# Feed-forward on x1 without its norm: the scale behind the ReLU, the bias as six bf16 rows

## The chip, the cores and the metric

One Trainium2 chip, all 8 cores. Each batch row of the input (4 of them) is shared by two cores, and each core computes 256 of its 512 tokens (with keys and values for all 512). The metric is the device time of the slowest core in microseconds.

## The reference

A pre-norm transformer block on x of shape (4, 512, 128). The norm has no weights.

```python
x = x + attn(layernorm(x), Wqa, Wqb, Wkva, Wkvb, Wout, bout)      # 16 heads of 8, 4 key heads, causal, rotary
x = x + ffn(layernorm(x), wi, bi, wo, bo, lora_A, lora_B, gate_w, gate_b)

# ffn, 8 experts with rank 16, top 2, hidden size 512
logits = h @ gate_w.T + gate_b
scores = softmax(logits); top_v, top_i = top_k(scores, 2); val_sum = top_v.sum(-1)
for e in range(8):
    gate = (top_i == e).sum(-1) * val_sum
    inter = h @ wi.T + bi + (h @ lora_A[e].T) @ lora_B[e].T
    out += gate * (relu(inter) @ wo.T + bo)
```

Only the two chosen experts count for a token, both with the same factor `val_sum`. So a core computes relu for the first and for the second choice, adds the two, multiplies by `wo` once and scales by `gate`.

## The kernel before

It is written by hand, engine by engine, in one block with semaphores; each engine runs its list in order. A core holds its 256 queries as QT = 2 tiles of 128 tokens and its keys as 4 tiles. PSUM has 8 banks of 512 f32 columns. An f32 matmul is two passes on PE.

Stages on the slowest core: loading, statistics, queries and keys up to about 13.8 us; attention to 34 us, in four groups of four heads: PE makes scores, DVE takes the row maximum (`max_unit`, L609, 12 of them), POOL (for the last group DVE) splits it in three bf16 parts, PE transposes these into `q_max_t`, PE makes the scores anew with the maximum subtracted (`exp_unit`), ScalarE takes the exponential (L406), PE multiplies by the values (`weigh_values`, L899). The order of the units on PE is written out by hand (L956 to L1013). One PSUM bank, `A_BANK`, is written for each transposed set of queries and for the output transposes in turn; `A_USES` gives the turns and `a_read` counts its readers. `keep_warm` (L917) is a bf16 matmul of ones into an unused bank.

After attention (L1015 to L1074) each of the two token tiles goes through: transpose of the last heads (L1019), division on DVE (L615, L620), transpose of `att` (L1023), copy (L443), matmul by the centred output weights (L1029) and by the plain ones (L1032), DVE's add of the centred residual (`x1_centred`, L693), bn_stats (L697), variance, POOL's power -0.5 (`rstd2`, L294), and in parallel the transpose of `x1_centred` and the matmul by lora_A and gate_w (L1040). Then `xn2` = centred x1 times `rstd2` (L710), its transpose (L1044), copy (L449) and the matmul by `wi` (L1056). DVE computes logits (L729), the places of the experts by comparing all pairs (L734 to L743), and `u`: the low-rank values times "this expert is my choice" (L750 for the first choice, L757 for second less first). PE transposes `u` (L1049), ScalarE copies, and PE adds the low-rank product to the same bank (L1064). ScalarE writes relu(value + bi) for the first choice (L468), PE adds the difference, DVE takes the second as max(value, -bi) plus the first (L783); max(v, -bi) + bi is relu(v + bi), and the missing bi is in `out_const` = 2 bo + (sum of wo times bi) (L660, from four matmuls at L967). At last `wo` (L1071), scale and residual (L789), and two stores.

On DVE ahead of the output transposes `centre(k)` (L625) makes `wout_centred` and the centred residual.

## Time and profile before

| | us |
|---|---|
| median of 3 runs | 52.47 (52.36 to 52.64) |
| profiled execution, whole | 52.25 |
| its span on the slowest core (core 2) | 50.3 |
| spans of the 8 cores | 49.4 to 50.3 |
| busy PE / DVE / ACT / POOL | 44.7 / 34.9 / 24.2 / 10.7 |

The span runs from the first to the last instruction of a core. What lies around it (1.95 us here) isn't in the trace. The durations in rows include an instruction's latency, so that two that follow each other may overlap in the rows; the step from start to start is what one costs in a full queue.

### The profile page before, as it was taken

How to read it: one execution, taken by the hardware profiler on the slowest of the kernel's cores; microseconds unless marked ns; L12 is line 12 of the kernel's file. 1: busy time of each engine (PE TensorE's matmuls, PEld its weight loads, DVE VectorE, ACT ScalarE, POOL GpSimd, SP SyncE). 2: the span in 40 equal slices, each digit the busy share in tenths (PEclk: the TensorE clock that was granted, in tenths of full speed). 3: DMA queues.
4: the chain of work that ended last, by engine and by line, in shares of the span. 5: the costliest groups of instructions: out<-in, count | busy, mean ns of one | idle time of the engine just before them, and what ended most of it. 6: DMA issues, size and time to landing. Idle time of an engine off the chain costs nothing.

```text
span 50.3 us, 1276 instructions; the slowest of 8 cores (49.4 to 50.3 us)
## 1 busy us (share of the span) xinstructions
PE 44.7 (89%) x489; PEld 28.1 (56%) x492; DVE 34.9 (69%) x113; ACT 24.2 (48%) x54; POOL 10.7 (21%) x38
## 2 busy tenths in 40 slices
PE   3999999999899877999999979999999799999900
PEld 1325457444458624646845837564565468789800
DVE  3208934796999999999999959244086997639140
ACT  0651430274994204994884699943330614960000
POOL 3982291034000174272330000000005000000000
PEclk9999999999999999999999999999999999999999
DMA  0299597300000000000000000000000000000002
GB/s 0 81 281 102 149 281 212 92 4 0 0 0 0 13 0 0 0 7 0 13 0 0 0 0 13 0 0 0 0 0 0 0 7 13 0 0 0 0 20 84
DMA packets 1126, 1.73 MB, mean 34 GB/s; under 512 B 128, under 2 KB 992, under 8 KB 1120
## 3 DMA queue, kind: packets, MB, share of 16 engines
q1 hardware_dynamic: 720, 1.39, 12.5%
q10 hardware_dynamic: 400, 0.26, 1.6%
q8 instruction: 4, 0.07, 0.5%
q14 instruction: 2, 0.02, 0.1%
HBM read 1.51 MB, written 0.13 MB: 33 GB/s over the span
## 4 chain that ended last, share of the span: by engine, by line
PE 58%; DVE 31%; issue 4%; ACT 1%; DVEq 1%
DVE neg_max L609 25%; PE ps L917 20%; PE ps L1064 7%; PE ps L899 5%; PE ps L1056 4%; PE ps L1071 3%; PE ps L936 2%; PE ps L924 2%; PE ps L873 2%; PE ps L809 2%; PE ps L1040 1%; PE ps L1029 1%; DVE q_max_t L649 1%; PE ps L1049 1%; PE ps L943 1%
## 5 line engine op out<-in xcount | busy, mean ns | idle before, releaser
L609 DVE TENSOR_REDUCE neg_max<-ps 128x2 f32<-128x1024 f32 (+1 forms) x12 | 14.0, 1218 | 0.0
L917 PE MATMUL ps<-const-bfloat16-1.0 128*128 128x512 bf16 x39 | 12.8, 444 | 1.1 <-PEq L1140 0.8
L406 ACT ACTIVATE probs<-ps 128x1024 f32<-128x1024 f32 (+1 forms) x12 | 10.3, 884 | 2.8 <-PE ps L884 2.7
L917 PEld LDWEIGHTS ps<-const-bfloat16-1.0 128*128 128x128 bf16 x42 | 4.3, 112 | 4.7 <-issue 2.6
L899 PE MATMUL ps<-probs,v_aug 128*32 128x256 f32 (+3 forms) x128 | 6.4, 307 | 0.0
L856 PE MATMUL ps<-k_t,q_t 64*128 64x256 bf16 (+1 forms) x32 | 4.7, 327 | 0.2
L294 POOL TENSOR_TENSOR rstd<-ve,neg_half 128x4 f32<-128x4 f32 (+1 forms) x2 | 1.8, 904 | 14.1 <-DVE ve L703 12.2
L873 PE MATMUL ps<-q_max_t,k_t 64*128 64x256 bf16 (+3 forms) x64 | 4.1, 233 | 0.4 <-ACT q_max_t L397 0.3
L809 PE MATMUL ps<-ident_b,q_parts 128*128 128x128 bf16 x32 | 3.1, 220 | 0.8 <-DVE q_parts L674 0.4
L1064 PE MATMUL ps<-u_t,wbig 128*128 128x256 f32 x16 | 3.8, 381 | 0.0
L809 PEld LDWEIGHTS ps<-ident_b,q_parts 128*128 128x128 bf16 x32 | 1.8, 97 | 3.0 <-issue 2.7
L899 PEld LDWEIGHTS ps<-probs,v_aug 128*32 128x32 f32 x128 | 2.9, 108 | 1.0 <-ACT probs L406 0.3
L873 PEld LDWEIGHTS ps<-q_max_t,k_t 64*128 64x128 bf16 x64 | 2.0, 94 | 2.2 <-DVE q_max_t L649 1.0
L1064 PEld LDWEIGHTS ps<-u_t,wbig 128*128 128x128 f32 x16 | 2.9, 190 | 0.5 <-ACT u_t L459 0.2
L397 ACT ACTIVATE q_t<-ps 128x512 bf16<-128x512 bf16 (+1 forms) x5 | 2.5, 516 | 1.4 <-PE ps L809 1.4
L861 PE MATMUL ps<-mask_b,ident_b 64*128 64x64 bf16 (+1 forms) x24 | 2.9, 198 | 0.0
L884 PE MATMUL ps<-mask_t,ident_b 64*128 64x128 bf16 (+1 forms) x20 | 2.9, 206 | 0.0
L884 PE MATMUL ps<-mask_t,swap_b 64*128 64x128 bf16 (+1 forms) x20 | 2.8, 206 | 0.0
L861 PEld LDWEIGHTS ps<-mask_b,swap_b 64*128 64x128 bf16 x24 | 2.3, 94 | 1.0
L861 PE MATMUL ps<-mask_b,swap_b 64*128 64x64 bf16 (+1 forms) x24 | 2.8, 198 | 0.0
L485 DVE BATCH_NORM_STATS2 st<-x_sb 128x6 f32<-128x128 f32 x4 | 1.0, 281 | 2.3 <-DMA x_sb<-x 2.3
L783 DVE SCALAR_TENSOR_TENSOR hid<-ps,neg_bi,relu 128x256 f32<-128x256 f32 x4 | 1.8, 484 | 1.2 <-ACT relu L468 1.2
(150 smaller groups left out, 76.9 us busy)
## 6 DMA issues: line engine op xcount, KB each, us to landing
wbig<-w_big SPq DMA_DIRECT2D x1, 902.0 KB, 8.7
x_sb<-x SPq DMA_DIRECT2D x2, 128.0 KB, 3.3
row_sb<-rows SPq DMA_DIRECT2D x1, 132.0 KB, 8.6
wa<-w_a ACTq DMA_DIRECT2D x1, 96.0 KB, 3.3
tab<-tables ACTq DMA_DIRECT2D x1, 92.0 KB, 3.6
y<-y_sb SPq DMA_DIRECT2D x1, 64.0 KB, 1.6
y<-y_sb ACTq DMA_DIRECT2D x1, 64.0 KB, 1.6
```

Of the source, the lines that this page charges most:

```text
L397: nc.scalar.activation(out[:, g, :, :].rearrange("p b (t q) -> p b t q", t=QT)[:, :, t * i:t * (i + 1), :], bank(A_BANK).bitcast(BF16).rea ...
L406: nc.scalar.activation(probs[:, g % 2, :, BANK * k:BANK * k + n], score_banks("exp", g, k)[:, :, 0:n], ACT.Exp, scale=SCALE).then_inc(exp_ ...
L609: nc.vector.tensor_reduce(out, src, AX.X, ALU.max, negate=True).then_inc(max_read, 1)
L809: last = nc.tensor.transpose(out[:, b * QN + t * P:b * QN + (t + 1) * P], q_parts[:, h:h + 2, :].rearrange("p h r -> p (h r)"), ident_b[:, :])
L856: nc.tensor.matmul(out[:, i, at * n:(at + 1) * n], q_t[rows_of_array(i), g, b, t * P:(t + 1) * P], k_t[rows_of_array(i), g // 2, 0:n], sta ...
L861: last = nc.tensor.matmul(blocks[:, i, :, 4 * t + 3 * high, :], place(i, high), mask_b[rows_of_array(i), i:i + 1, :].to_broadcast([HALF, l ...
L873: nc.tensor.matmul(out[:, i, col:col + QN - j * HALF], k_t[rows_of_array(i), g // 2, j * P:(j + 1) * P], q_max_t[rows_of_array(i), g, b, j ...
L884: last = nc.tensor.matmul(own, place(i, high), mask_t[rows_of_array(i), i:i + 1, :].to_broadcast([HALF, len(cols), HALF]), start=False, st ...
L899: last = nc.tensor.matmul(pv_ps[32 * h:32 * h + 32, j * HALF:QN], v_aug[:, j, 2 * (g // 2) + i, g % 2, :], probs[:, g % 2, i, col:col + QN ...
L917: nc.tensor.matmul(bank(warm_bank)[:, 0:cols], ones, one_rows[:, 0:cols], start=True, stop=True)
L1056: nc.tensor.matmul(bank(HID_BANK + c)[:, 0:QN], wi_t[:, c, :], xn2_t[:, :], start=True, stop=False, skip_group_check=True)
L1064: nc.tensor.matmul(bank(HID_BANK + c)[:, 0:QN], lb_t[:, c, :], u_t[:, k, :], start=False, stop=True, skip_group_check=True).then_inc(lora_ ...
```

## The change

Centring and scaling by `rstd2` are taken out of the way from x1 to the hidden layer. The centring moves into the weights: one 128x128 matrix `centre` = identity - 1/128 is multiplied on PE with `wi` and with lora_A and gate_w (in place of the `const_ps` matmuls), and ScalarE copies `wi_centred` and `la_gate_centred`. The scale moves behind the ReLU, which allows it since rstd is positive: relu(rstd v + bi) = rstd relu(v + bi std). So the bias needs the deviation of each token as factor: both `bi` and `std2` = `ve2` * `rstd2` are split in three bf16 parts by POOL, and six products of parts (TERMS = 6) are added by four matmuls with six rows, `bi_rows` by `std_rows`. The final factor is `gate_scaled` = gate * `rstd2`; `out_const` is only 2 bo and is made on POOL.

x1 itself: `x_bias` is added by a matmul with the identity into the same PSUM bank as the product with `wout`; DVE takes the statistics from PSUM, ScalarE copies x1. Routing: `low_t` holds the low-rank inputs with tokens as columns (one matmul of 256 columns), the choice alone is transposed (bf16, `chosen`), and DVE multiplies the two from PSUM into `u_t`.

```diff
-A_USES = [..., ("q_max", 3), ("out", 0)]
+A_USES = [..., ("q_max", 3), ("bias", 0), ("out", 0)]
...
+            def split_deviation():
+                by_token = lambda a, n: a[:, :].rearrange("p (t o) -> p t o", o=1).to_broadcast([P, QT, n])
+                pool.wait_ge(rstd2_done, 1)
+                nc.gpsimd.tensor_tensor(std2[:, :], ve2[:, :], rstd2[:, :], ALU.mult).then_inc(std_split, 1)
+                pool.wait_ge(std_split, 1)
+                nc.gpsimd.tensor_copy(std_parts[:, :, 0:4:3], by_token(std2, 2)).then_inc(std_split, 1)
+                pool.wait_ge(std_split, 2)
+                nc.gpsimd.tensor_tensor(std_rest[:, :], std2[:, :], std_parts[:, :, 0], ALU.subtract).then_inc(std_split, 1)
+                nc.gpsimd.tensor_copy(std_parts[:, :, 5], std2[:, :]).then_inc(std_split, 1)
+                pool.wait_ge(std_split, 4)
+                nc.gpsimd.tensor_copy(std_parts[:, :, 1:5:3], by_token(std_rest, 2)).then_inc(std_split, 1)
+                pool.wait_ge(std_split, 5)
+                nc.gpsimd.tensor_tensor(std_parts[:, :, 2], std_rest[:, :], std_parts[:, :, 1], ALU.subtract).then_inc(std_split, 1)
...
+                if g == 2:
+                    split_bias()
+                    nc.gpsimd.tensor_scalar(out_const[:, :], bo_row, 2.0, None, ALU.mult).then_inc(const_done, 1)
...
+            act.wait_ge(centred_full, 1)
+            nc.scalar.activation(wi_centred[:, :], bank(CENTRED_BANK), ACT.Copy).then_inc(centred_copied, 1)
+            act.wait_ge(centred_full, 2)
+            nc.scalar.activation(la_gate_centred[:, :], bank(CENTRED_BANK)[:, 0:P + NE], ACT.Copy).then_inc(centred_copied, 1)
...
+                act.wait_ge(bn2_done, t + 1)
+                nc.scalar.activation(x1[:, t, :], bank(X1_BANK[t])[:, 0:E], ACT.Copy).then_inc(x1_done, 1)
...
-            for t in range(QT):
-                act.wait_ge(xn2t_full, t + 1)
-                nc.scalar.activation(xn2_t[:, t * P:(t + 1) * P], bank(XN2_BANK[t])[:, 0:P], ACT.Copy).then_inc(xn2t_done, 1)
...
+            act.wait_ge(low_full, 1)
+            nc.scalar.activation(low_t[:, :], bank(LOW_BANK)[:, 0:QN], ACT.Copy).then_inc(low_done, 1)
+            act.wait_ge(std_full, 1)
+            nc.scalar.activation(std_rows[:, :], bank(STD_BANK).bitcast(BF16)[0:TERMS, 0:QN], ACT.Copy).then_inc(std_copied, 1)
...
-                    if g == 1 and k == 1:
-                        dve.wait_ge(row_in, 16)
-                        dve.wait_ge(const_full, 1)
-                        nc.vector.scalar_tensor_tensor(out=out_const[:, :], in0=bo_row, scalar=2.0, in1=const_ps,
...
-            nc.vector.tensor_scalar(neg_bi[:, :], bi, -1.0, None, ALU.mult)
-            for k in range(4):
-                centre(k)
+            dve.wait_ge(a_full, a_place("bias", 0)[0] + 1)
+            nc.vector.tensor_copy(bi_rows[:, :], bank(A_BANK).bitcast(BF16)[0:TERMS, 0:F]).then_inc(a_read, 1)
...
-                nc.vector.tensor_tensor(x1_centred[:, t, :], bank(CENTRED_BANK[t])[:, 0:E], x_bias_centred[:, t, :], ALU.add)\
...
+                dve.wait_ge(x1_full, t + 1)
+                nc.vector.bn_stats(st2[:, t, :], bank(X1_BANK[t])[:, 0:E]).then_inc(bn2_done, 1)
...
-                nc.vector.tensor_scalar(xn2[:, t, :], x1_centred[:, t, :], rstd2[:, t:t + 1], None, ALU.mult).then_inc(xn2_done, 1)
...
+                dve.wait_ge(chosen_full, k + 1)
+                dve.wait_ge(low_done, 1)
+                nc.vector.tensor_tensor(u_t[:, k, :], low_t[:, :], bank(CHOSEN_BANK[k]).bitcast(BF16)[:, 0:QN], ALU.mult).then_inc(ut_done, 1)
...
+            pe.wait_ge(centre_done, 1)
+            nc.tensor.matmul(bank(CENTRED_BANK), centre[:, :], wbig[:, 0:F], start=True, stop=True).then_inc(centred_full, 1)
```

`split_bias` does to `bi` what `split_deviation` does to `std2`, in four operations. The new order on PE shows at two places, with line numbers of each kernel. First the end of attention, before, where `probs,v_aug` is the unit of group 3 and key tile 0 and `ident_f,o_sb` the output transposes:

```order
L884 MATMUL ps<-mask_t,ident_b 128x128
L899 MATMUL ps<-probs,v_aug 32x256 [waits exp_done]
L899 MATMUL ps<-probs,v_aug 32x256 x3
L909 MATMUL ps<-ident_f,o_sb 128x128 [waits o_copied,a_read]
L909 MATMUL ps<-ident_f,o_sb 128x128
```

And after:

```order
L880 MATMUL ps<-mask_t,ident_b 128x128
L1008 MATMUL ps<-ident_b,bi_parts 6x128 [waits bi_split,a_read]
L1008 MATMUL ps<-ident_b,bi_parts 6x128 x3
L895 MATMUL ps<-probs,v_aug 32x256 [waits exp_done]
L895 MATMUL ps<-probs,v_aug 32x256 x3
L905 MATMUL ps<-ident_f,o_sb 128x128 [waits o_copied,a_read]
L905 MATMUL ps<-ident_f,o_sb 128x128
```

Four transposes of the bias parts stand ahead of the unit, and the output transposes now wait for DVE's copy of them, since both use `A_BANK`. Second PE's list from the transposes of centred x1 to the first low-rank matmul (`u_t,wbig`), before:

```order
L1036 MATMUL ps<-ident_f,x_centred 128x128 [waits centred_done] x2
L917 MATMUL ps<-const-bfloat16-1.0 128x512
L1040 MATMUL ps<-wbig,x_t 128x136 [waits x1t_done] x2
L917 MATMUL ps<-const-bfloat16-1.0 128x512 x4
L1044 MATMUL ps<-ident_f,xn 128x128 [waits xn2_done] x2
L1056 MATMUL ps<-xn_t,wbig 128x256 [waits xn2t_done]
L1056 MATMUL ps<-xn_t,wbig 128x256
L1049 MATMUL ps<-ident_f,u 128x128 [waits u_done]
L1049 MATMUL ps<-ident_f,u 128x128
L1056 MATMUL ps<-xn_t,wbig 128x256 x2
L1064 MATMUL ps<-u_t,wbig 128x256 [waits ut_done]
```

And after, from the logits on:

```order
L1040 MATMUL ps<-la_gate_centred,x_t 128x8 [waits x1t_done] x2
L1046 MATMUL ps<-x_t,wi_centred 128x256 x2
L1058 MATMUL ps<-x_t,la_gate_centred 128x256
L1046 MATMUL ps<-x_t,wi_centred 128x256
L1062 MATMUL ps<-ident_b,std_parts 6x128 [waits std_split]
L1062 MATMUL ps<-ident_b,std_parts 6x128
L1046 MATMUL ps<-x_t,wi_centred 128x256
L1052 MATMUL ps<-ident_b,chosen 128x128 [waits chosen_done,logit_done]
L1052 MATMUL ps<-ident_b,chosen 128x128
L1069 MATMUL ps<-std_rows,bi_rows 128x256 [waits std_copied]
L1069 MATMUL ps<-std_rows,bi_rows 128x256 x3
L1076 MATMUL ps<-u_t,wbig 128x256 [waits ut_done]
```

The four `wi` matmuls follow the logits at once; a wait for POOL's six steps stands ahead of the fourth, and the low-rank input, the deviation's and the bias's work stand ahead of the first low-rank matmul.

## Rows read from the trace of the kernel before

**Rows 1.** The page: busy time, granted clock by slice, chain by engine.
```profile
PE 44.7 (89%) x489; PEld 28.1 (56%) x492; DVE 34.9 (69%) x113; ACT 24.2 (48%) x54; POOL 10.7 (21%) x38
...
PEclk9999999999999999999999999999999999999999
...
PE 58%; DVE 31%; issue 4%; ACT 1%; DVEq 1%
```

**Rows 2.** Timeline (start, duration, engine, line, what), 19 to 25.3 us.
```profile
19.08 0.60 ACT L397 ACTIVATE q_max_t<-ps 128x512 bf16<-128x512 bf16 x1 [2.46 <-PE ps L809]
...
19.45 0.28 DVE L660 SCALAR_TENSOR_TENSOR out_const<-row_sb,ps 128x128 f32<-128x128 f32 x1
19.64 1.22 DVE L609 TENSOR_REDUCE neg_max<-ps 128x2 f32<-128x1024 f32 x1
...
24.12 1.02 ACT L406 ACTIVATE probs<-ps 128x1024 f32<-128x1024 f32 x1 [0.52 <-PE ps L884]
...
25.20 0.39 PE L856 MATMUL ps<-k_t,q_t 64*128 64x512 bf16 x2
```

**Rows 3.** Timeline, the end of attention.
```profile
32.10 0.64 PE L899 MATMUL ps<-probs,v_aug 128*32 128x256 f32 x8
...
32.67 0.44 PE L909 MATMUL ps<-ident_f,o_sb 128*128 128x128 f32 x2
33.03 0.16 PEld L899 LDWEIGHTS ps<-probs,v_aug 128*32 128x32 f32 x8 [0.17 <-ACT probs L406]
...
33.44 0.29 DVE L620 TENSOR_TENSOR att<-ps,rcp 128x128 f32<-128x128 f32 x1
...
33.97 0.45 ACT L440 ACTIVATE o_sb<-ps 128x128 f32<-128x128 f32 x2 [0.67 <-PE ps L899]
```

**Rows 4.** Timeline: four bf16 transposes, and a DVE copy of 512 columns.
```profile
18.66 0.38 PE L809 MATMUL ps<-ident_b,q_parts 128*128 128x128 bf16 x4 [0.37 <-POOL q_parts L340]
...
29.84 0.42 DVE L649 COPY q_max_t<-ps 128x512 bf16<-128x512 bf16 x1 [0.57 <-PE ps L809]
```

**Rows 5.** Timeline, from the centred sum to the first choice.
```profile
36.58 0.49 DVE L693 TENSOR_TENSOR x_centred<-ps,x_bias_centred 128x128 f32<-128x128 f32 x2 [1.28 <-PE ps L1029]
...
36.98 0.48 DVE L697 BATCH_NORM_STATS2 st<-x_centred 128x6 f32<-128x128 f32 x2
...
37.96 0.72 POOL L294 TENSOR_TENSOR rstd<-ve,neg_half 128x2 f32<-128x2 f32 x1 [12.20 <-DVE ve L703]
...
38.71 0.48 DVE L710 TENSOR_SCALAR xn<-x_centred,rstd 128x128 f32<-128x128 f32 x2 [0.44 <-POOL rstd L294]
...
39.11 0.35 DVE L729 SCALAR_TENSOR_TENSOR logit<-ps,rstd,row_sb 128x8 f32<-128x8 f32 x2
...
39.95 1.13 PE L1056 MATMUL ps<-xn_t,wbig 128*128 128x256 f32 x4 [0.37 <-ACT xn_t L449]
...
40.54 0.42 DVE L750 SCALAR_TENSOR_TENSOR u<-place,low_rank 128x256 f32<-128x256 f32 x1
```

**Rows 6.** Timeline, PE's low-rank (L1064) and down (L1071) passes.
```profile
42.16 1.03 PE L1064 MATMUL ps<-u_t,wbig 128*128 128x256 f32 x4
...
43.24 2.78 PE L1064 MATMUL ps<-u_t,wbig 128*128 128x256 f32 x12
...
45.86 1.95 PE L1071 MATMUL ps<-wbig,hid 128*128 128x128 f32 x16
```

**Rows 7.** Timeline of POOL: first and last of four dependent small operations.
```profile
17.41 0.22 POOL L334 CAST q_parts<-neg_max 128x8 bf16<-128x8 f32 x1 [5.37 <-DVE neg_max L609]
...
18.28 0.23 POOL L340 TENSOR_TENSOR q_parts<-max_rest,q_parts 128x8 bf16<-128x8 f32 x1
```

**Rows 8.** Timeline: POOL's subtraction, DVE's L556 beside it, and L556 alone.
```profile
10.46 0.48 POOL L323 TENSOR_TENSOR rest_k<-rk,k_parts 128x128 f32<-128x128 f32 x1 [2.73 <-ACT k_parts L384]
...
10.70 0.38 DVE L556 TENSOR_TENSOR rest_q<-rq,q_parts 128x128 f32<-128x128 f32 x1
...
13.00 0.28 DVE L556 TENSOR_TENSOR rest_q<-rq,q_parts 128x128 f32<-128x128 f32 x1
```

More of the change, by code:

```diff
@@ L777, in _ @@
             last.then_inc(rest_y, 1)
+            nc.vector.tensor_tensor(gate_scaled[:, :], gate[:, :], rstd2[:, :], ALU.mult).then_inc(rest_y, 1)
             for c in range(FC):
@@ L965, in _ @@
             pe.wait_ge(big_in, 16)
-            for c in range(FC):
-                last = nc.tensor.matmul(const_ps, bi[:, c:c + 1].to_broadcast([P, P]), wo_t[:, c, :],
-                                        start=c == 0, stop=c == FC - 1)
-            last.then_inc(const_full, 1)
+            pe.wait_ge(centre_done, 1)
+            nc.tensor.matmul(bank(CENTRED_BANK), centre[:, :], wbig[:, 0:F], start=True, stop=True).then_inc(centred_full, 1)
             max_unit(1, 1)
             a_write("q_max", 0)
-            keep_warm(4, A_BANK)
+            keep_warm(3, A_BANK)
+            pe.wait_ge(centred_copied, 1)
+            nc.tensor.matmul(bank(CENTRED_BANK)[:, 0:P + NE], centre[:, :], la_gate_t, start=True, stop=True).then_inc(centred_full, 1)
             expanded_queries("q_max", 0, max_split, 1)
@@ L1008, in _ @@
             exp_unit(3, 2)
+            a_write("bias", 0)
+            pe.wait_ge(bi_split, 4)
+            for c in range(FC):
+                last = nc.tensor.transpose(bank(A_BANK).bitcast(BF16)[0:TERMS, c * P:(c + 1) * P], bi_parts[:, c, :], ident_b[:, :])
+            last.then_inc(a_full, 1)
             weigh_values(3, 0)
@@ L1013, in _ @@
             weigh_values(3, 3)
-            keep_warm(2, TAIL_WARM)
+            pe.wait_ge(bias_added, 2)
+            pe.wait_ge(a_read, a_done("out", 0))
+            for t in range(QT):
+                nc.tensor.matmul(bank(X1_BANK[t])[:, 0:E], ident_f[:, :], x_bias[:, t, :], start=True, stop=False,
+                                 skip_group_check=True)
             for t in range(QT):
@@ L1031, in _ @@
+            keep_warm(2, TAIL_WARM)
             for t in range(QT):
-                nc.tensor.matmul(bank(X1_BANK[t])[:, 0:E], att_t[:, t * P:(t + 1) * P], wout, start=True, stop=True).then_inc(x1_full, 1)
-            for t in range(QT):
-                pe.wait_ge(centred_done, t + 1)
-                nc.tensor.transpose(bank(X1_T_BANK[t])[:, 0:P], x1_centred[:, t, :], ident_f[:, :]).then_inc(x1t_full, 1)
-            keep_warm(1, ROUTER_WARM)
+                pe.wait_ge(x1_done, t + 1)
+                nc.tensor.transpose(bank(X1_T_BANK[t])[:, 0:P], x1[:, t, :], ident_f[:, :]).then_inc(x1t_full, 1)
@@ new lines, in _, with hidden_units, transpose_chosen @@
+            last.then_inc(logit_full, 1)
+            def hidden_units(c):
+                nc.tensor.matmul(bank(HID_BANK + c)[:, 0:QN], wi_centred[:, c * P:(c + 1) * P], x1_t[:, :], start=True, stop=False,
+                                 skip_group_check=True)
+            def transpose_chosen(k):
+                pe.wait_ge(chosen_done, k + 1)
+                for t in range(QT):
+                    last = nc.tensor.transpose(bank(CHOSEN_BANK[k]).bitcast(BF16)[:, t * P:(t + 1) * P],
+                                               chosen[:, k, t, :, :].rearrange("p e r -> p (e r)"), ident_b[:, :])
+                last.then_inc(chosen_full, 1)
@@ new lines, in _ @@
+            hidden_units(0)
+            hidden_units(1)
+            nc.tensor.matmul(bank(LOW_BANK)[:, 0:QN], la_gate_centred[:, 0:P], x1_t[:, :], start=True, stop=True).then_inc(low_full, 1)
+            hidden_units(2)
+            pe.wait_ge(std_split, 6)
+            for t in range(QT):
+                last = nc.tensor.transpose(bank(STD_BANK).bitcast(BF16)[0:TERMS, t * P:(t + 1) * P], std_parts[:, t, :], ident_b[:, :])
+            last.then_inc(std_full, 1)
+            hidden_units(3)
```

159 lines of the change are left out of this document (62 added, 97 removed).

## The prediction

> **What bounds the kernel now.** I read the page first [rows 1]: PE is busy for 89% of the span at full granted clock, and in the chain that ended last 58% is PE and 31% DVE. A share is an average, so I then read the chain and the timeline stage by stage on the slowest core. Up to 28.4 us DVE sets the pace: its twelve row maxima follow each other without a gap, and the one foreign piece is `out_const` [rows 2]. From 29.4 to 34 us PE carries the last attention units [rows 3]. From 34 to 39.95 us it is a relay of short steps: transpose, copy, matmul, add, statistics, power, scale, transpose, copy; PE's warming matmuls fill the holes and do no work. From 39.95 us PE has real work to the end: 4 `wi` matmuls, 8 low-rank ones, 8 down ones [rows 5, 6]. So what counts is when the PE stream of the last 8 us may start, and how much stands in it ahead of the first low-rank matmul.
>
> **The change, part by part.** The sum is made against the profiled execution: 52.25 us, of which 50.3 us are span. The median of the runs is 0.22 us above that, and I carry the difference over.
>
> *Weights centred early (15 to 19 us).* Eight matmul passes for `const_ps` go, two passes of 512 columns come: 8 x 128 against 2 x 512 columns is the same PE time. The second centring matmul and one warming matmul less cancel too. ScalarE gets two copies; 128x512 takes 0.60 (the row of its `q_max_t` copy) and both fit ahead of that copy at 19.08, which waits for PE [rows 2]. If that cover failed, the copy and the maxima behind it would move by what is late. The subtraction that makes `centre` stands on DVE just ahead of its wait for `rstd1`, which it shares with POOL's power: nothing, and 0.2 if that wait were gone. `out_const` leaves DVE, where it held the next maximum back by 0.20 (19.45 to 19.64) [rows 2]. That is at most 0.20 saved. But the units of group 3 wait for exponentials, not for DVE: the PE matmul at 25.20 starts 0.06 after the exponential that began at 24.12 (1.02 long) ends [rows 2], and this one hangs on ScalarE, which gets no time back. I take 0.05, ends 0 and 0.20.
>
> *Bias rows (32 us).* POOL's four small operations and `out_const` fall into POOL's 12.2 us hole ahead of `rstd2` [rows 5]. On PE four bf16 transposes now stand ahead of the unit at 32.10 [rows 3]. Four such take 0.38 from the first's start to the last's end [rows 4]; then DVE copies 512 columns (0.42) [rows 4], and `out_transpose` waits for that copy since it uses the same bank: 32.10 + 0.38 + 0.42 + two hand-overs of some 0.06 = 33.02, against 32.67 now [rows 3]. Beside it the unit at 32.10 moves by about 0.3, so the copy ends last. All that follows is 0.36 later; the waits for exponentials behind it [0.17, rows 3] had been covered from 33.03 on and don't absorb it, since the units behind already follow on PE. Lower bound: if the order of waits hides the copy, 0.24; upper 0.45.
>
> *`x_bias` into the PSUM sum (34 us).* Four f32 passes of 128 columns (0.11 each, by the 16 in 1.95 of [rows 6]) take the place of two warming matmuls, but wait for DVE's division at 33.44 + 0.29 + 0.36 = 34.09, so they end at about 34.6 to 34.7, when the transposes of `o_sb` are due (its copies run from 33.97 + 0.36) [rows 3]. I take 0.03.
>
> *Centred sum gone (36 us).* Now: matmul by `wout_centred`, DVE's add at 36.58, statistics at 36.98 [rows 5]. After: the first matmuls are by `wout` and start and cost the same, and the statistics read PSUM where the add stood. That is 0.40 gained, which pays for 0.36 + 0.03. The statistics begin at 36.98 - 0.02, and `rstd2` comes at nearly its present time (its second tile waits for one step less: 0.08 earlier, POOL from 37.9 to 38.6).
>
> *Normalised tile gone (37 to 40 us).* This is the gain. After: statistics 36.96 to 37.44, the second ScalarE copy into `x1` ends 0.31 later at 37.73; from a finished tile in SBUF to the first `wi` matmul by way of transpose and copy takes 39.95 - (38.71 + 0.48) = 0.76 today [rows 5], so 38.49; the second tile's two logit passes add 0.22. `wi` starts at 38.72 in place of 39.95: 1.23 earlier, and the waits for the power and the scaling are off PE's path. The logits start DVE's routing at 38.84 in place of 39.11 [rows 5].
>
> *What stands ahead of the first low-rank matmul.* Now 39.95 to 42.16 = 2.21 [rows 5, 6]. A pass of 256 columns takes (45.86 - 43.24)/12 = 0.218 [rows 6]. After: `wi` 8 passes 1.74, `low` 2 passes 0.43 (new), deviation transposes 0.11 and choice transposes 0.11 by the price of [rows 4], then the result's way to DVE 0.22, the product `u_t` on DVE 0.42 (like `u` at 40.54 [rows 5]) and 0.06 back. The four bias matmuls (4 x 0.11) lie inside that 0.70. Sum 3.09: the first low-rank matmul at 41.81, 0.35 earlier. So of 1.23 only 0.35 is left: the rest was waiting which new PE work and a DVE step between two PE steps now fill.
>
> *POOL's split of the deviation.* Six operations after `rstd2`, five in a dependent chain. Four dependent ones take (18.28 + 0.23 - 17.41)/4 = 0.28 each [rows 7]: 38.60 + 0.08 + 5 x 0.28 + 0.2 = 40.3. PE asks for them after `wi` 0, 1, `low` and `wi` 2: 38.72 + 8 x 0.218 = 40.46. In time by 0.15. This is the thinnest cover here: each further 0.1 is paid in full. While POOL works DVE runs the routing steps with two SBUF inputs, and there the trace warns: the same subtraction L556 takes 0.38 beside a POOL operation and 0.28 without [rows 8]. The Trainium skill, "SBUF — State Buffer", section "Who interferes with whom", says that a VectorE instruction with two SBUF inputs contends with a GpSimd instruction that reads SBUF, one waiting for the other; by it three of DVE's steps (both `lead` and `above`) can hold POOL up, which is my first rival. With the row the sum stands as it is, with the rule it loses about 0.2.
>
> *The end.* 16 low-rank passes 3.49 and the second choice transposes in bf16 at 0.11, not 0.21 (43.03 to 43.24) [rows 6]: down starts at 41.81 + 3.60 = 45.41 in place of 45.86. DVE's gate chain now runs behind the second `u_t` and ends about 0.3 later than the low-rank results want it, but down's first matmul needs `hid` 0 only at 45.41, and that is there at about 45.3. ReLU without bias costs the same. Down, `y_sb` and the store are unchanged.
>
> *Sum.* Ahead of the last stage -0.02, first low-rank matmul and transposes: 45.41 - 45.86 = -0.45; the `x1` path's own slack is not that exact, so I forecast -0.43. Profiled execution 51.82; **median 52.04, say 52.05 us** (-0.8%). Ends of the unknown costs: -0.45 - 0.15 (all of `out_const`) - 0.12 (bias block 0.24) = -0.7; the other end comes from the rivals.
>
> **Rivals.** (1) *POOL late by contention.* Three collisions of 0.1 [rows 8] less 0.15 cover, up to each POOL step waiting out a whole DVE step: PE stands at the deviation transposes for 0.15 to 0.5. Time 52.2 to 52.5. For it: POOL and DVE work at the very same time here; against: the operations are of 2 to 6 elements.
> (2) *Bias block hidden.* The delay at 32 us is taken up by the waits for exponentials and the full `out_const` gain comes through: 51.75 to 51.85. Against it: PE's units follow one another with gaps of 0.17 at most.
> (3) *Slower.* POOL's six steps cost nearer to its 128-element operation (0.48 [rows 8]) than to 0.28: at 0.45 each, 38.68 + 6 x 0.45 = 41.4, PE stands 0.95 at the deviation transposes and everything behind moves, since `wi` 3, the choice and the bias matmuls are queued behind that wait and DVE's `u_t` waits for the choice. 52.47 - 0.43 + 0.95 = 53.0. It turns the sign where the split ends after 40.9. For it: strided and broadcast forms that this trace doesn't show.
> (4) *The change doesn't do what it says:* the stream still waits for something tied to `rstd2`. By the order of instructions the only such wait is the deviation's, so this leaves 52.4 to 52.6 at a small chance. A fall of the granted clock would cost over 1 us in the last 7; in the present trace PE stands idle 0.37 us ahead of 39.95 [rows 5] at full clock [rows 1], and no hole over 0.4 comes.
>
> **How the numbers follow.** Forecast 0.48, (1) 0.25, (2) 0.10, (3) 0.10, (4) with the clock 0.07. About 0.5% (0.26 us) is what a measurement of this kernel can tell from no change. Faster by more than that: forecast and (2), and the mild end of (1), less the weak end of the forecast: 0.57. Within: most of (1) and (4): 0.29. Slower: (3) and the bad end of (4): 0.14. The range leaves out most of (3): 51.75 to 52.65.
>
> **What will show it.** Maxima end at about 28.35; `out_transpose` at about 33.0; statistics at 36.9 to 37.0 on PSUM; first `wi` matmul at 38.6 to 38.8 with POOL's power still or just done; no idle PE ahead of the deviation transposes (else rival 1 or 3, and POOL's steps in the trace say which); PE idle 0.2 to 0.3 ahead of the first low-rank matmul, which waits for `u_t` and starts near 41.8; down near 45.4. Wrong would be: maxima later because ScalarE's new copies push `q_max_t`, a division at 33.8 that holds PE's `x_bias` matmuls far beyond the `o_sb` copies, or a DVE gate chain that `hid` waits for until down waits too.

## The result, and the profile after

The changed kernel takes 52.23 us (median of 22 runs), the kernel before 52.46 (22 runs): ratio 0.9963, interval 0.9945 to 0.9981. I had forecast 52.05. The direction is right and the time lies in the range, but the gain is 0.4%, half of the 0.8% that I had worked out, and less than half of it lies where I had worked it out.

The profiled execution took 51.76 us, 0.49 less than the one of before, which is more than the change brings. To compare two traces one needs a point from which both are the same. The stage ahead of the first row maximum (loading, projections) ends at another time on every core and in every execution: in the kernel before the first maximum starts between 12.86 and 13.79 us on the eight cores, in the changed one between 12.64 and 13.56. From that point on the eight cores of a run agree within about 0.02 us. So every time below that is called a landmark is **counted from the start of the first `neg_max` reduction**, as the median of the eight cores. The rows of the slowest core show the base. Timeline of the kernel before (start, duration, engine, line, what): the first maximum, and the first `y_sb`:

```profile
13.79 1.22 DVE L609 TENSOR_REDUCE neg_max<-ps 128x4 f32<-128x1024 f32 x1
...
47.69 0.61 DVE L789 SCALAR_TENSOR_TENSOR y_sb<-ps,gate,y_rest 128x128 f32<-128x128 f32 x2 [1.08 <-PE ps L1071]
```

The same two of the changed kernel:

```profile
13.56 1.22 DVE L641 TENSOR_REDUCE neg_max<-ps 128x4 f32<-128x1024 f32 x1
...
47.36 0.61 DVE L785 SCALAR_TENSOR_TENSOR y_sb<-ps,gate_scaled,y_rest 128x128 f32<-128x128 f32 x2 [1.15 <-PE ps L1083]
```

47.69 - 13.79 = 33.90 before and 47.36 - 13.56 = 33.80 after. From the first maximum on the gain is 0.10 us, 0.2% of the time, where the runs show 0.23 us, or 0.4%. The other 0.13 lies outside the spans. The time of a run less the span of its slowest core is 1.93 us in the mean of 23 runs of the kernel before, and 1.80 in the mean of 12 runs of the changed kernel beside them. So that part is spent ahead of a core's first instruction or behind its last, where no trace shows it. The page of the changed kernel answers to [rows 1]:

```profile
PE 45.0 (90%) x492; PEld 28.1 (56%) x492; DVE 32.7 (65%) x103; ACT 24.4 (49%) x54; POOL 13.1 (26%) x49
...
PEclk9999999999999999999999999999999999999999
```

DVE has lost 2.2 us of work and POOL gained 2.4; PE, which bounds the tail, has gained 0.3. The granted clock is full throughout, so no part of the difference is the clock's. Now the tail, from the timeline of the changed kernel, which answers to [rows 3, 5 and 6] (PEld is PE's weight load):

```profile
32.75 0.44 PE L905 MATMUL ps<-ident_f,o_sb 128*128 128x128 f32 x2
...
36.53 0.52 DVE L696 BATCH_NORM_STATS2 st<-ps 128x6 f32<-128x128 f32 x2 [1.15 <-PE ps L1032]
...
38.36 1.11 PE L1046 MATMUL ps<-x_t,wi_centred 128*128 128x256 f32 x4
...
39.95 0.38 PE L1046 MATMUL ps<-x_t,wi_centred 128*128 128x256 f32 x1
40.26 0.28 PE L1062 MATMUL ps<-ident_b,std_parts 128*6 128x128 bf16 x2
40.46 0.30 PEld L1046 LDWEIGHTS ps<-x_t,wi_centred 128*128 128x128 f32 x2
40.47 0.70 PE L1046 MATMUL ps<-x_t,wi_centred 128*128 128x256 f32 x2
41.00 0.28 PE L1052 MATMUL ps<-ident_b,chosen 128*128 128x128 bf16 x2
...
41.79 1.13 PE L1076 MATMUL ps<-u_t,wbig 128*128 128x256 f32 x4
...
42.76 0.28 PE L1052 MATMUL ps<-ident_b,chosen 128*128 128x128 bf16 x2
...
42.87 2.81 PE L1076 MATMUL ps<-u_t,wbig 128*128 128x256 f32 x12
...
45.51 0.27 PE L1083 MATMUL ps<-wbig,hid 128*128 128x128 f32 x1
```

The steps come in the order and of the kind that I had forecast. What the reader is to see is the starts on PE, since the next step can start before the modelled end of the one before. The last pass of `wi` 2 starts at 39.95; a pass of 256 f32 columns takes 0.217 to the next start, so PE could begin the deviation's transposes at 40.17, but begins them at 40.26. `wi` 3 starts 0.21 later at 40.47, though four bf16 transposes took 0.38 by [rows 4], and it fills 0.53 to the choice's transposes at 41.00, where two passes take 0.43. The landmarks, with those of the forecast taken back to the same base (each less 13.79; `y_sb` as 33.89 less the forecast's 0.45):

| start of | before | forecast | after | after - before |
|---|---|---|---|---|
| 6th row maximum | 5.85 | 5.65 | 5.67 | -0.18 |
| 10th row maximum | 10.72 | 10.67 | 10.72 | 0 |
| output transposes | 18.88 | 19.23 | 19.19 | +0.32 |
| statistics of x1 | 23.19 | 23.17 | 22.97 | -0.22 |
| `wi` 0 | 26.15 | 24.93 | 24.80 | -1.36 |
| deviation transposes | - | 26.67 | 26.70 | |
| transposes of the first choice | - | 27.21 | 27.44 | |
| first low-rank matmul | 28.37 | 28.02 | 28.23 | -0.14 |
| first down matmul | 32.06 | 31.62 | 31.95 | -0.11 |
| first `y_sb` | 33.89 | 33.44 | 33.80 | -0.10 |

The stream starts 0.13 earlier than forecast and is 0.33 later than forecast at the down matmuls, so it loses 0.46 on the way: 0.16 ahead of the deviation's transposes, 0.20 from there to those of the first choice, and 0.12 behind the first low-rank matmul (0.02 comes back between).

### The profile page after: what moved, and what is told of

Its sections match the earlier page's. It is cut to its first block, busy times and chain, and to the rows that moved or that the text cites. A ratio compares the mean times of both kernels' runs of the same rounds, so it can differ in the third digit from the quotient of the medians.

```text
span 50.0 us, 1281 instructions; the slowest of 8 cores (49.1 to 50.0 us)
## 1 busy us (share of the span) xinstructions
PE 45.0 (90%) x492; PEld 28.1 (56%) x492; DVE 32.7 (65%) x103; ACT 24.4 (49%) x54; POOL 13.1 (26%) x49
## 2 busy tenths in 40 slices
DMA packets 1127, 1.74 MB, mean 35 GB/s; under 512 B 128, under 2 KB 992, under 8 KB 1120
## 4 chain that ended last, share of the span: by engine, by line
PE 57%; DVE 34%; issue 2%; ACT 1%; DVEq 1%
DVE neg_max L641 28%; PE ps L913 18%; PE ps L1076 8%; PE ps L895 4%; PE ps L1046 4%; PE ps L1083 3%; PE ps L932 2%; PE ps L920 2%; PE ps L869 2%; PE ps L805 2%; PE ps L1032 1%; DVE q_max_t L660 1%; PE ps L1019 1%; PE ps L1040 1%; PE ps L939 1%
## 5 line engine op out<-in xcount | busy, mean ns | idle before, releaser
L913 PE MATMUL ps<-const-bfloat16-1.0 128*128 128x512 bf16 x36 | 11.6, 444 | 0.8 <-PEq L1152 0.8
L913 PEld LDWEIGHTS ps<-const-bfloat16-1.0 128*128 128x128 bf16 x36 | 3.7, 113 | 4.2 <-issue 2.6
L338 POOL CAST q_parts<-neg_max 128x8 bf16<-128x8 f32 x3 | 0.7, 218 | 8.6 <-DVE neg_max L641 8.6
L852 PEld LDWEIGHTS ps<-k_t,q_t 64*128 64x128 bf16 x32 | 1.4, 94 | 2.1 <-issue 0.8
```

The source lines that it names most:

```text
L852: nc.tensor.matmul(out[:, i, at * n:(at + 1) * n], q_t[rows_of_array(i), g, b, t * P:(t + 1) * P], k_t[rows_of_array(i), g // 2, 0:n], sta ...
L913: nc.tensor.matmul(bank(warm_bank)[:, 0:cols], ones, one_rows[:, 0:cols], start=True, stop=True)
```

## The experiments

All the others start from the changed kernel. First the same kernel again, to learn how far landmarks and times repeat.

> The changed kernel as it is, beside the others of this job. Loading differs from execution to execution, so I compare stretches from the start of the first row maximum (DVE TENSOR_REDUCE neg_max) on. In the two traces at hand the first y_sb starts 33.90 us after it before the change and 33.80 after it. Theory A: the gain of the change is this 0.10 us and no more, so 33.80 again and a ratio near 0.997. Theory B: the 0.49 us between the two profiled executions are real, so a ratio near 0.990.

Measured: 52.26 us (12 runs), ratio 0.9962, interval 0.9938 to 0.9986. The landmarks repeat within 0.01: output transposes 19.20, `wi` 0 24.80, low-rank 28.24, `y_sb` 33.80. Theory A holds for the part behind the first maximum: one profile of a kernel settles it to about 0.01 us, where the times of whole runs settle a gain to some 0.1.

### What the bias block at 32 us costs

```diff
-            a_write("bias", 0)                    # ahead of weigh_values(3, 0)
-            pe.wait_ge(bi_split, 4)
-            for c in range(FC): ... transpose(bank(A_BANK) ..., bi_parts[:, c, :], ident_b)
...
             exp_unit(2, 2)
+            pe.wait_ge(bi_split, 4)               # ahead of expanded_queries("q_max", 3, ...)
+            for c in range(FC): ... transpose(upper half of bank(A_BANK) ...)
```

DVE's copy and the output transposes wait for this block by two semaphores of their own, no longer by a turn of `A_BANK`.

> The four bias transposes move from ahead of the unit at 32 us into PE's wait for the last split of the maxima (28.8 us), into the unused half of the same bank; DVE's copy of them then lies in its own idle time. Theory A: the block costs its 0.32 us in full (output transposes start 19.19 us after the first maximum, 18.88 before the change), nothing behind it hides any of it: output transposes back at 18.88, first y_sb at 33.48, ratio near 0.991. Rival: the delay is partly taken up behind, by the x_bias matmuls and by PE's queue in the hidden stage: 33.6 to 33.8.

Measured: 51.92 us, ratio 0.9883 (0.9841 to 0.9924). Timeline of this kernel:

```profile
14.17 1.22 DVE L642 TENSOR_REDUCE neg_max<-ps 128x4 f32<-128x1024 f32 x1
...
29.34 0.39 PE L1001 MATMUL ps<-ident_b,bi_parts 128*6 128x128 bf16 x4
...
29.44 0.19 DVE L680 TENSOR_TENSOR q_parts<-max_rest,q_parts 128x8 bf16<-128x8 f32 x1
...
29.78 0.38 PE L806 MATMUL ps<-ident_b,q_parts 128*128 128x128 bf16 x4
...
33.03 0.44 PE L907 MATMUL ps<-ident_f,o_sb 128*128 128x128 f32 x2
...
47.64 0.61 DVE L786 SCALAR_TENSOR_TENSOR y_sb<-ps,gate_scaled,y_rest 128x128 f32<-128x128 f32 x2 [1.15 <-PE ps L1084]
```

PE does the four transposes at 29.34 while it would wait for DVE's last part of the maxima (29.44 + 0.19), and the transposes of `q_parts` still start when those are ready (29.78 - 14.17 = 15.61; after: 29.17 - 13.56 = 15.61). The output transposes stand at 33.03 - 14.17 = 18.86, as before the change, and the first `y_sb` at 33.48. The block cost 0.32, it costs nothing in the hole, and everything behind it moves by that amount, as theory A had it.

### Whether `out_const` on DVE matters

```diff
-                    nc.gpsimd.tensor_scalar(out_const[:, :], bo_row, 2.0, None, ALU.mult).then_inc(const_done, 1)
+                    if g == 1 and k == 1:
+                        dve.wait_ge(row_in, 16)
+                        nc.vector.scalar_tensor_tensor(out=out_const[:, :], in0=bo_row, scalar=1.0, in1=bo_row, ...)
```

> The changed kernel with one edit undone: out_const is made on DVE again, between the sixth and the seventh row maximum (2 x bo, 0.28 us), and no longer on POOL. Times count from the start of the first row maximum. My theory: the maxima of groups 0 to 2 get later by the 0.18 us that the change had won there, but the group behind them waits for exponentials on ScalarE, so from the tenth maximum on (10.72) nothing moves: exponential 11 at 18.89 and the first y_sb at 33.80 as in the changed kernel. Rival (the saving comes through to the end, as half of my forecast's second rival had it): exponentials and y_sb are 0.18 later, y_sb at 33.98.

Measured: one run at 51.81 us. Timeline of this kernel:

```profile
13.45 1.22 DVE L640 TENSOR_REDUCE neg_max<-ps 128x4 f32<-128x1024 f32 x1
...
19.11 0.28 DVE L669 SCALAR_TENSOR_TENSOR out_const<-row_sb 128x128 f32<-128x128 f32 x1
19.31 1.22 DVE L640 TENSOR_REDUCE neg_max<-ps 128x2 f32<-128x1024 f32 x1
...
47.24 0.61 DVE L788 SCALAR_TENSOR_TENSOR y_sb<-ps,gate_scaled,y_rest 128x128 f32<-128x128 f32 x2 [1.15 <-PE ps L1086]
```

The sixth maximum is 0.18 later (19.31 - 13.45 = 5.86), the tenth stands at 10.72 as in both other kernels, and `y_sb` at 33.80. Moving `out_const` to POOL brings nothing behind the tenth maximum: the 0.18 is waited away ahead of the maxima of the last group. That PE waits for exponentials there is what I expected; this run shows only that the 0.18 has gone by then.

### How much cover POOL's split has

```diff
+                for i in range(4):
+                    nc.gpsimd.tensor_tensor(std_dummy[:, :], ve2[:, :], rstd2[:, :], ALU.mult).then_inc(pad, 1)
+                    pool.wait_ge(pad, i + 1)
                 nc.gpsimd.tensor_tensor(std2[:, :], ve2[:, :], rstd2[:, :], ALU.mult).then_inc(std_split, 1)
```

> The changed kernel with four more POOL operations of 128x2 in front of the split of the deviation, each waiting for the one before it: the split takes some 4 x 0.27 = 1.1 us longer. Times from the start of the first row maximum. My theory: the cover of POOL's split is 0.44 us (split done at 26.26, PE asks at 26.70), so the transposes of the deviation start 1.1 - 0.44 + 0.06 for the hand-over = 0.7 later (27.4 in place of 26.70), everything behind follows in full, and the first y_sb comes at 34.5 in place of 33.80; had the added operations fitted into the cover, nothing would move. Rival (my forecast's first: POOL and DVE hold each other up while both work): the added operations run beside DVE's routing steps, so POOL's steps take 0.35 or more each, or DVE's lead, above and place steps get longer by 0.1 each than in the changed kernel (0.36 for the two lead, 0.29 each for above and place), and y_sb comes later than 34.8.

Measured: one run at 53.16 us, the first `y_sb` at 34.65. POOL in the timeline of the changed kernel, where the first maximum is at 13.56:

```profile
38.37 0.19 POOL L362 TENSOR_TENSOR std<-ve,rstd 128x2 f32<-128x2 f32 x1
...
39.04 0.24 POOL L367 CAST std_parts<-std 128x2 bf16<-128x2 f32 x1
...
39.62 0.20 POOL L371 TENSOR_TENSOR std_parts<-std_rest,std_parts 128x2 bf16<-128x2 f32 x1
```

And POOL, DVE and PE of the kernel with four more operations, where it is at 14.09:

```profile
39.93 0.29 DVE L738 TENSOR_TENSOR above<-lead,tab 128x128 f32<-128x128 f32 x1
40.02 0.25 POOL L367 TENSOR_TENSOR std<-ve,rstd 128x2 f32<-128x2 f32 x1
...
40.57 0.29 DVE L753 TENSOR_SCALAR chosen<-place 128x256 bf16<-128x256 f32 x1
...
40.61 0.30 POOL L371 TENSOR_TENSOR std_rest<-std,std_parts 128x2 f32<-128x2 f32 x1
...
41.38 0.20 POOL L376 TENSOR_TENSOR std_parts<-std_rest,std_parts 128x2 bf16<-128x2 f32 x1
...
41.64 0.27 PE L1067 MATMUL ps<-ident_b,std_parts 128*6 128x128 bf16 x2 [0.78 <-POOL std_parts L376]
```

In the changed kernel the split takes 39.82 - 38.37 = 1.45 us and ends at 26.26, PE comes for it at 26.70: cover 0.44, where I had put 0.15. With four more operations it ends at 27.50 (1.25 later), PE starts 0.05 behind it at 27.55, 0.85 later than in the changed kernel, and `y_sb` is 0.85 later. My number was 0.7: the four cost 0.28 each (1.12, not 1.08) and the split itself got longer by the rest. That rest is the contention of the rival, in small: single POOL steps take 0.25 beside DVE's `above` and 0.30 beside its `chosen` instead of 0.19 or 0.20, while DVE's steps keep their lengths. In the changed kernel one step (39.04, beside DVE's `lead`) shows 0.24 for 0.19. `above` and `lead` have two SBUF inputs. The rule of the Trainium skill that I had cited ("SBUF — State Buffer", section "Who interferes with whom") agrees with the trace in part: two POOL steps beside them are 0.05 longer, but those of the changed kernel at 39.34 and 39.62, which run in part beside `above` (39.40 to 39.69), keep their 0.19 and 0.20. Beside `chosen`, which reads one tile, it is 0.10. In the changed kernel it is all under the cover. The price that my slower rival needed (0.45 for a step) is nowhere.

### What the bias costs in the tail

Left out: the deviation's transposes, ScalarE's copy of them, and the four bias matmuls; the hidden units then have no bias.

```diff
-            pe.wait_ge(std_split, 6)
-            for t in range(QT): ... transpose(bank(STD_BANK) ..., std_parts[:, t, :], ident_b[:, :])
...
-            for c in range(FC): nc.tensor.matmul(bank(HID_BANK + c)[:, 0:QN], bi_rows[...], std_rows[:, :], ...)
```

> The changed kernel without the bias in the hidden layer: the two transposes of the deviation, ScalarE's copy of them and the four bias matmuls are left out (POOL's split stays); so the hidden units are ReLU of x1 by wi plus low-rank parts, with no bias. It measures what the bias costs in the tail. Times from the start of the first row maximum. My forecast had priced it at 0.11 (two bf16 transposes), since the four matmuls lie in the wait for u_t: then the first y_sb comes at 33.69 in place of 33.80. Theory now: the detour to bf16 between wi 2 and wi 3 also leaves 0.3 of bare weight loads, so wi 3 begins 0.30 earlier and its first pass is 0.10 shorter: the choice's transposes at 27.04 in place of 27.44, first low-rank matmul at 27.83 in place of 28.23, y_sb at 33.40.

Measured: one run at 51.99 us; PE's timeline:

```profile
14.03 1.22 DVE L639 TENSOR_REDUCE neg_max<-ps 128x4 f32<-128x1024 f32 x1
...
40.20 1.03 PE L1044 MATMUL ps<-x_t,wi_centred 128*128 128x256 f32 x4
41.07 0.28 PE L1050 MATMUL ps<-ident_b,chosen 128*128 128x128 bf16 x2
41.86 0.70 PE L1066 MATMUL ps<-u_t,wbig 128*128 128x256 f32 x2 [0.51 <-DVE u_t L744]
```

Four passes of `wi` follow each other in 41.07 - 40.20 = 0.87, 0.217 each, and the choice's transposes start at 27.04, against 27.44 in the changed kernel; the first low-rank matmul is 0.40 earlier, and so is `y_sb` (33.40). Two short transposes cost 0.40, nearly four times what I had put. The 0.87 also holds the passage from an f32 pass to the choice's bf16 transposes, and no time is lost there. The four bias matmuls cost nothing: with and without them the first low-rank matmul comes 0.79 behind the start of the choice's transposes, since it waits for `u_t`.

### Why two transposes cost 0.40: f32 or bf16

```diff
+                nc.gpsimd.tensor_copy(std_wide[:, :, :], std_parts[:, :, :]).then_inc(std_split, 1)   # f32
...
-            pe.wait_ge(std_split, 6)
+            pe.wait_ge(std_split, 7)
...
-                last = nc.tensor.transpose(bank(STD_BANK).bitcast(BF16)..., std_parts[:, t, :], ident_b[:, :])
+                last = nc.tensor.transpose(bank(STD_BANK)..., std_wide[:, t, :], ident_f[:, :])
```

> The changed kernel, but the deviation's six terms are copied once more into an f32 tile (a seventh POOL operation, 0.28, inside POOL's cover of 0.44) and transposed in f32 instead of bf16. Times from the start of the first row maximum. My theory: what my forecast priced too low is the passage from f32 matmuls to short bf16 transposes and back, in which weight loads stand bare; with f32 transposes of 0.11 each, as the kernel before had them between its wi matmuls, the stream closes up. The two transposes then take 0.22 and leave no hole: wi 3 begins about 0.08 earlier than in the changed kernel though the transposes themselves are dearer, its first pass is shorter by 0.1, the transposes of the first choice start at 27.26 in place of 27.44, and the first y_sb comes at about 33.65 in place of 33.80. Rival (the holes come from something else, such as the hand-over of semaphores, and only the price of the passes counts): f32 transposes add 0.1, y_sb at 33.8 to 33.9.

Measured: one run at 52.25 us, whose first maximum came late (14.02); landmarks as expected. PE's timeline:

```profile
14.02 1.22 DVE L644 TENSOR_REDUCE neg_max<-ps 128x4 f32<-128x1024 f32 x1
...
40.63 0.38 PE L1065 MATMUL ps<-ident_f,std_wide 128*6 128x128 f32 x2
40.85 0.60 PE L1049 MATMUL ps<-x_t,wi_centred 128*128 128x256 f32 x2
41.29 0.27 PE L1055 MATMUL ps<-ident_b,chosen 128*128 128x128 bf16 x2
```

The transposes now take 0.22 instead of 0.21 to the next start, but they begin 0.09 sooner (26.61 against 26.70), and `wi` 3 takes 41.29 - 40.85 = 0.44 to the choice instead of 41.00 - 40.47 = 0.53. `y_sb` at 33.62: transposes that are busy for longer (0.38 for the pair, 0.28 in bf16) make the kernel 0.17 faster.

### Bare weight load or change of type

```diff
             last.then_inc(std_full, 1)            # the deviation's bf16 transposes
+            keep_warm(1, TAIL_WARM)
             hidden_units(3)
```

> The changed kernel with one warming matmul (bf16, 512 columns, does no work of its own) between the deviation's transposes and wi 3. Times from the start of the first row maximum. It tells what makes the passage from bf16 to f32 dear. If it is the f32 weight load that a short bf16 matmul is too short to hide, the long one hides it: wi 3 begins some 0.17 later but its first pass is 0.1 shorter, so the transposes of the choice start 0.07 to 0.10 later (27.51 to 27.54 in place of 27.44) and y_sb comes at 33.87 to 33.90. If it is the change of type itself, the 0.216 of the added matmul is paid in full: transposes of the choice at 27.66, y_sb at 34.01.

Measured: one run at 52.39 us; PE's timeline:

```profile
14.02 1.22 DVE L641 TENSOR_REDUCE neg_max<-ps 128x4 f32<-128x1024 f32 x1
...
40.73 0.27 PE L1062 MATMUL ps<-ident_b,std_parts 128*6 128x128 bf16 x2
40.93 0.39 PE L913 MATMUL ps<-const-bfloat16-1.0 128*128 128x512 bf16 x1
40.93 0.42 PEld L1046 LDWEIGHTS ps<-x_t,wi_centred 128*128 128x128 f32 x2
41.16 0.59 PE L1046 MATMUL ps<-x_t,wi_centred 128*128 128x256 f32 x2
41.59 0.27 PE L1052 MATMUL ps<-ident_b,chosen 128*128 128x128 bf16 x2
```

Behind a long bf16 matmul `wi` 3 takes 0.43, not 0.53: the missing 0.10 has gone though the change of type is there. But `wi` 3 starts 0.24 later, not 0.17, so the choice comes at 27.57 and `y_sb` at 33.93, between the two forecasts and somewhat nearer to the first. What this settles: the 0.10 inside `wi` 3 is a weight load with nothing before it to hide it. In the changed kernel that load starts with its matmul (40.46 and 40.47), here 0.23 ahead of it (40.93 and 41.16), and the 0.10 is gone.

What it doesn't settle are two gaps around the deviation's bf16 transposes, each 0.09, which f32 transposes take away. One is ahead of them. The other is behind them: two such transposes take 0.11 to the next start where no gap follows (42.87 - 42.76 for those of the second choice in the changed kernel), here 40.93 - 40.73 = 0.20. The matmul behind that gap is bf16 here and f32 in the changed kernel, so neither an f32 load nor a change of type makes it. I had expected the long matmul to take up part of this gap, and it did not.

### The choice ahead of `wi` 3

```diff
-            hidden_units(3)
             pe.wait_ge(logit_done, 1)
             transpose_chosen(0)
+            hidden_units(3)
```

> PE transposes the first choice ahead of the fourth wi matmul in place of behind it; chosen is ready 26.78 us after the first maximum and PE reached its transpose only at 27.44. Theory A: PE's idle 0.14 us ahead of the first low-rank matmul goes, since DVE multiplies while PE does wi 3 and the bias matmuls: first low-rank matmul 28.23 to about 28.08, first y_sb 33.65. Rival (the loss is in PE's own steps, which the order does not change, and wi 3 now pays its exposed weight load behind another two short transposes): 33.75 to 33.85.

Measured: 52.18 us, ratio 0.9943 (0.9913 to 0.9974), `y_sb` at 33.72: 0.07 earlier, half of what theory A had, and 0.03 ahead of the rival's range. PE's timeline:

```profile
14.13 1.22 DVE L641 TENSOR_REDUCE neg_max<-ps 128x4 f32<-128x1024 f32 x1
...
41.06 0.27 PE L1052 MATMUL ps<-ident_b,chosen 128*128 128x128 bf16 x2
41.17 0.65 PE L1046 MATMUL ps<-x_t,wi_centred 128*128 128x256 f32 x2
...
42.29 0.48 PE L1076 MATMUL ps<-u_t,wbig 128*128 128x256 f32 x1
```

The choice's transposes start 0.52 earlier (26.93), `u_t` is ready at 27.66, but PE has `wi` 3 and the bias to do first and comes to the low-rank matmul at 28.15. The wait for `u_t` is gone and PE's own stream, holes included, bounds. `wi` 3 follows the bf16 transposes with no gap here, and its pair is busy for 0.65, against 0.70 in the changed kernel and 0.60 behind f32 transposes: half of the load is hidden.

### Together

> hole and early together. Theory A: the two add, first y_sb 33.33 to 33.35 us after the first maximum, ratio to the kernel before 0.988 to 0.990. Rival: once PE is earlier, DVE's gate chain (hid 0 starts at 31.20 now, down at 31.95) ends last and holds down back: 33.4 to 33.5.

Measured: the bias block in the hole and the choice ahead of `wi` 3 together give 51.81 us, ratio 0.9873 (0.9834 to 0.9913), `y_sb` at 33.40. The two gains as measured (0.32 and 0.07) add. Theory A had 33.33 to 33.35, since it counted the 0.15 that I had expected of the second edit. The time is the rival's, but not its cause: from `hid` 0 to the first down matmul it takes 0.75 here as in the changed kernel (30.81 to 31.56, 31.20 to 31.95), so `hid` does not hold PE back more than before.

> The changed kernel with three edits: the transposes of the bias parts in PE's wait at 28.8 us, the first choice's transposes ahead of wi 3, and the deviation transposed in f32 out of an f32 tile. Times from the start of the first row maximum. The kernel with the first two edits has its first y_sb at 33.40. My theory (bare weight loads): one of the two passages between f32 and bf16 is not there any more in front of the deviation transposes, but bf16 transposes of the choice still stand ahead of wi 3, so 0.05 to 0.1 is gained: y_sb at 33.30 to 33.35, time some 0.1% to 0.2% below that kernel's 0.9873 of before. Rival: f32 transposes only add their 0.1, y_sb at 33.50.

Measured: 51.87 us, ratio 0.9869 (0.9829 to 0.9910), `y_sb` at 33.40: the f32 transposes bring nothing here, and neither forecast held. PE's timeline:

```profile
13.88 1.22 DVE L645 TENSOR_REDUCE neg_max<-ps 128x4 f32<-128x1024 f32 x1
...
40.18 0.38 PE L1066 MATMUL ps<-ident_f,std_wide 128*6 128x128 f32 x2
40.50 0.27 PE L1056 MATMUL ps<-ident_b,chosen 128*128 128x128 bf16 x2
```

The deviation's transposes begin at 26.30 instead of 26.38, but the choice's stand at 26.61 with and without that: DVE ends `chosen` only at 26.46, and 0.15 lies between that and the transposes in both kernels. What PE won ahead it waits away.

> The changed kernel with the transposes of the bias parts in PE's wait at 28.8 us and the deviation transposed in f32 (order of wi 3 and the choice as in the change). Times from the start of the first row maximum. The two edits touch different places, 0.32 was measured for the first and 0.174 for the second, so if they add: y_sb at 33.30, the best of all, time about 0.986 of before or less. Rival: as with the choice ahead of wi 3, where the f32 transposes brought nothing (33.40 with and without them), another wait takes over once the stream is earlier, such as DVE's choice being done at 26.46 or POOL's copy at 26.22: y_sb at 33.40 or more.

Measured: 51.81 us, ratio 0.9882 (0.9859 to 0.9906). DVE in the timeline:

```profile
13.89 1.22 DVE L645 TENSOR_REDUCE neg_max<-ps 128x4 f32<-128x1024 f32 x1
...
47.19 0.61 DVE L789 SCALAR_TENSOR_TENSOR y_sb<-ps,gate_scaled,y_rest 128x128 f32<-128x128 f32 x2 [1.15 <-PE ps L1087]
```

`y_sb` stands at 33.30, the earliest of all, 0.59 ahead of the kernel before: 0.32 and 0.17 add to the change's 0.10. The runs don't tell this version from the two before it; all three lie 1.2 to 1.3% below the kernel before and beat the changed kernel by 0.8 to 0.9% of the time.

## Where the forecast was wrong, and what it had right

**Right.** What the change does where: `wi` no longer waits for `rstd2` and starts 1.36 earlier (forecast 1.23); most of that is taken back ahead of the low-rank matmuls, which wait for `u_t`; the bias block costs 0.32 (forecast 0.36); `x_bias` costs 0 (forecast 0.03), since from the second copy of `o_sb` to the transposes of `att` it is 1.32 in both kernels; the four bias matmuls lie in the wait for `u_t`. The granted clock stayed full.

**The steps that failed.** The forecast put the whole gain of 0.43 us inside the span and nothing outside it. Inside, 0.10 came; 0.13 more came outside, a term that the forecast had at nothing by carrying over the difference between span and time. That the total still is half of the forecast, and in the range, is luck to that extent. The cost of the PE work between `wi` 0 and the first down matmul is the term that failed inside the span. At the first down matmul the forecast had -0.44 against the kernel before by landmarks, the trace has -0.11. By its terms:

- *"Deviation transposes 0.11"*: 0.40, by the run without them. This is the largest miss, +0.29. The transposes themselves take their 0.11; 0.10 is the weight load of `wi` 3 laid bare, and 0.09 ahead of them and 0.09 behind are the two gaps. I had taken the price from [rows 4], where such transposes stand among their like and only the passes count.
- *"`wi` 8 passes 1.74, `low` 2 passes 0.43"*: the eight passes ahead of the deviation's transposes (`wi` 0 to 2 and `low`) took 1.81 by their starts, not 1.74, +0.07, and all of it in the first: the first four passes are busy for 1.11 (38.36), four passes in a full stream for 1.03 [rows 6]. The choice's transposes and `u_t` came out 0.02 cheaper. With the 0.29 this makes the 3.43 from `wi` 0 to the first low-rank matmul, in place of 3.09.
- *"down starts at 41.81 + 3.60"*: 3.72, where the kernel before took 3.70. The second choice's bf16 transposes do take only 0.11 (42.76 to 42.87), as forecast. But the first low-rank pass now starts after PE's wait for `u_t`, and the four passes ahead of those transposes are busy for 1.13 instead of 1.03 [rows 6]; the twelve behind them take 2.64 (42.87 to 45.51) instead of 2.62. What the transposes save, the bare load takes back. Miss +0.12.
- *"Centred sum gone: statistics at 36.96"*: 0.20 better. 0.07 of it is the bias block and `x_bias`, each a little cheaper than forecast. Besides, the matmul starts 0.33 behind the start of the `att_t` copy (36.00 - 35.67) instead of 0.42 (36.01 - 35.59), and the statistics follow the matmul by 0.53, where the add followed it by 0.57. From there to `wi` 0 it took 1.83, not 1.76. Together -0.13.
- *"`out_const`: 0.05"*: 0. Neither my value nor the full gain of the second rival. It is not in the forecast's sum either: -0.40 + 0.36 + 0.03 is -0.01, and I took -0.02.

-0.44 + 0.29 + 0.07 - 0.02 + 0.12 - 0.13 = -0.11. The three that failed on the costly side share one cause for about 0.28 of their 0.48: an f32 pass that follows a pause or a short bf16 transpose is 0.07 to 0.10 longer, and I had priced every pass by [rows 6], where none does. The rows had it before: the four `wi` passes at 39.95, which follow a pause of 0.37, are busy for 1.13 [rows 5], the four low-rank passes at 42.16 for 1.03 [rows 6]. Another 0.18 are the two gaps, whose cause is open.

Three readings of the forecast were wrong without a price. The row maxima do not follow each other without a gap but for `out_const`: two copies of `q_max_t` on DVE stand between them too, at 23.04 and 26.83, and two in the changed kernel as well. An f32 pass of 128 columns is 0.12 by "16 in 1.95", which holds the latency of the last one; by starts it is 0.11. And POOL's split had 0.44 of cover, not 0.15.

**The rivals.** POOL late by contention (0.25): refuted, cover 0.44, though the contention is there at 0.05 for one step. Bias block hidden (0.10): refuted for this order, and made true by an edit. Slower by POOL's steps (0.10): refuted, 0.26 to 0.30 a step. That the change doesn't do what it says: refuted. PE has no wait for the power ahead of `wi` 0, and the logit passes ahead of it start at 37.88, while POOL's power still runs (37.55 to 38.28); `wi` 0 follows the last of them at 38.36. The measured time lies where the first rival had put it, but not for its reason.

**What stays open.** What makes the time outside the spans 0.13 us shorter. It is so in every kernel that has the change: the time less the longest span is 1.81 in the mean of 6 runs with the bias block in the hole. There the landmarks give 0.42 us, with these 0.12 it is 0.54, and the ratio gives 0.6 (0.4 to 0.8 by its interval). The start of the first maximum settles nothing more: on the slowest core it lies between 13.45 and 14.17 us in the profiles of the changed kernel and its versions, and at 13.79 in the one of before. Nor did a run settle what the two gaps of 0.09 around the deviation's bf16 transposes are. They are not the price of bf16 behind f32 as such, since the first choice's transposes follow an f32 pass with no gap.

## What to carry to other kernels

Price a matmul that goes into a stream by its neighbours as well as by its columns: here a pair of bf16 transposes between f32 matmuls, cheaper by its rows, cost 0.17 us more than the same pair in f32. An f32 pass behind a pause is dearer than one in a full stream, so take the price of each from a row in its own place. A step that is moved ahead in a relay pays only until the next thing that is late, so for each edit name that next thing (exponentials, `u_t`, `chosen`). And compare traces from the first landmark behind the noisy part: it turned a spread of 0.5 us between executions into 0.01. It shows only what lies inside the span, though; compare the time less the longest span as well.
